# A causal convolution as four accumulated matmuls, and a skip term as a diagonal matmul, in an eight-core state-space layer

**Profile.** The page is one execution under the profiler, slowest core; times in us unless marked ns, Lnnn a source line. Parts: engine busy times, 40 slices in busy tenths (PEclk is TensorE's granted clock), DMA queues, the critical chain, the costliest instruction groups (busy, mean ns, idle before and its releaser), DMA issues.

```text
span 335.4 us, 4148 instructions; the slowest of 8 cores (330.6 to 335.4 us)
## 1 busy us (share of the span) xinstructions
PE 213.3 (64%) x1141; PEld 176.2 (53%) x1141; DVE 264.3 (79%) x770; ACT 117.2 (35%) x291; POOL 152.8 (46%) x193
## 2 busy tenths in 40 slices
PE   0147848987984993599964196983996764304033
PEld 0036627756883972388843075972796554203032
DVE  5185294744899679779999999789968999996986
ACT  1045434577370242452420252151633425003010
POOL 5122374213175449171199434129313933944921
PEclk9999795697997898599589578589587796557555
DMA  3791640026020110101100000000000000000001
GB/s 79 181 191 42 130 122 2 1 59 183 31 53 14 47 36 13 43 5 48 48 0 2 0 0 3 0 0 0 4 0 1 1 2 0 0 1 0 0 0 31
DMA packets 10133, 11.51 MB, mean 34 GB/s; under 512 B 3456, under 2 KB 5696, under 8 KB 10048
## 3 DMA queue, kind: packets, MB, share of 16 engines
q1 hardware_dynamic: 10112, 11.27, 13.8%
HBM read 10.93 MB, written 0.33 MB: 34 GB/s over the span
## 4 chain that ended last, share of the span: by engine, by line
DVE 42%; PE 29%; issue 7%; POOL 3%; ACT 3%; DVEq 0%; ACTq 0%; POOLq 0%
DVE XC L718 6%; PE bank L1488 4%; PE bank L1478 3%; PE bank L1507 3%; PE bank L1517 2%; DVE GB L811 2%; DVE st_t L628 2%; PE bank L1387 2%; PE bank L1332 2%; PE bank L1349 1%; PE bank L1414 1%; DVE YT L799 1%; DVE QWV L651 1%; DVE reg L831 1%; DVE ST L859 1%
## 5 line engine op out<-in xcount | busy, mean ns | idle before, releaser
L488 POOL TENSOR_TENSOR CTE<-ECR,CT 64x512 f32<-64x512 f32 x16 | 22.8, 1423 | 70.8 <-PE bank L1464 40.3
L718 DVE SCALAR_TENSOR_TENSOR XC<-XR,CW,XC 128x256 f32<-128x256 f32 x48 | 36.9, 834 | 2.3 <-ACT XC L1085 2.3
L769 DVE TENSOR_TENSOR_SCAN ES<-DAR,MK 128x512 f32<-128x512 f32 x16 | 25.8, 1610 | 8.1 <-DMA DAR<-decay_rows 8.1
L1556 PE MATMUL bank<-reg,G 128*128 128x128 f32 x64 | 12.2, 368 | 22.7 <-ACT reg L1185 22.7
L1556 PEld LDWEIGHTS bank<-reg,G 128*128 128x128 f32 x64 | 11.5, 277 | 23.4 <-ACT reg L1185 21.9
L1507 PE MATMUL bank<-reg,W 128*128 128x256 f32 x64 | 23.3, 535 | 0.0
L1462 PE MATMUL bank<-MT,XDT 128*64 128x128 f32 x128 | 22.5, 316 | 0.0
L1499 PE MATMUL bank<-MK,reg 128*128 128x128 f32 x16 | 4.7, 411 | 26.3 <-ACT reg L1145 26.1
L1507 PEld LDWEIGHTS bank<-reg,W 128*128 128x128 f32 x64 | 16.7, 273 | 5.1 <-ACT reg L1154 1.2
L526 POOL TENSOR_TENSOR QV<-QV,QM 128x256 f32<-128x256 f32 x5 | 4.2, 840 | 33.0 <-DVE QV L654 33.0
L1464 PE MATMUL bank<-CTE,HS 128*64 128x128 f32 x128 | 19.1, 309 | 0.0
(11 more groups left out here) (223 smaller groups left out, 678.9 us busy)
## 6 DMA issues: line engine op xcount, KB each, us to landing
DAR<-decay_rows SPq DMA_DIRECT2D x16, 256.0 KB, 3.7
ECR<-decay_rows SPq DMA_DIRECT2D x16, 128.0 KB, 4.2
X<-in_tokens_dram SPq DMA_DIRECT2D x4, 256.0 KB, 9.1
reg<-in_pos_dram SPq DMA_DIRECT2D x1, 512.0 KB, 8.8
G<-in_dft_dram SPq DMA_DIRECT2D x1, 512.0 KB, 8.8
W<-in_L_attn_a_mlp_w_dram SPq DMA_DIRECT2D x2, 256.0 KB, 6.9
GI<-in_idft_dram SPq DMA_DIRECT2D x1, 512.0 KB, 7.7
WI<-in_L_attn_a_W_in_dram SPq DMA_DIRECT2D x1, 322.0 KB, 5.1
```

Of the source, the lines that this page charges most:

```text
L488: pool.tensor_tensor(heads(CTE[0:NS, c % 2, :]), heads(ECR[:, c % 4, :]), CT[0:NS, c % 4].unsqueeze(1).broadcast_to((NS, NH, P)), ALU.mult)\
L718: ins = dve.scalar_tensor_tensor(out=dst, in0=XR[:, u, m, k:k + PT], scalar=CW[:, m, k:k + 1], in1=dst, op0=ALU.mult, op1=ALU.add)
L769: dve.tensor_tensor_scan(ES[:, :, :].rearrange("p h t -> p (h t)"), DAR[:, c % 4, :], IDENT4, 0.0, ALU.mult, ALU.add).then_inc(es_ready, 1)
L1556: mm = pe.matmul(DFT_B[n % 3][:, r * P:(r + 1) * P], G[:, s, r, :], N3[:, s, :], start=True, stop=True)
```

**Starting point.**

- measured, median of 3 (lowest to highest): 338.18 us (335.57 to 338.19)
- profiled execution, span of its slowest core: 335.4 us
- DVE busy: 264.3 us, 79%
- PE busy / weight loads: 213.3 us, 64% / 176.2 us
- POOL busy: 152.8 us, 46%
- ACT busy: 117.2 us, 35%
- chain that ended last: DVE 42%, PE 29%, issue 7%

**Reference program.**

```python
x = x + mamba_block(layernorm(x))      # sequence 2048, width 128, two sequences
x = x + mx_ffn(layernorm(x)); x = x + fft_conv(layernorm(x)); x = x + mx_ffn(layernorm(x))

# in the mamba block: DIN=256, 4 heads of 64, state 64, 4 taps
zxbcdt = h @ W_in
z, xBC, dt = zxbcdt[..., :DIN], zxbcdt[..., DIN:DIN + CONV_DIM], zxbcdt[..., DIN + CONV_DIM:]
xBC = silu(causal_depthwise_conv(xBC, conv_w) + conv_b)       # y[t] = sum_k w[k] xBC[t - 3 + k]
xs, Bc, Cc = xBC[..., :DIN], xBC[..., DIN:DIN + DSTATE], xBC[..., DIN + DSTATE:]
# recurrence h = dA*h + dtx (x) B ; y = h . C
y = ys + D_param * xs
y = rmsnorm(y * silu(z), norm_w) @ W_out
```

**Patch.** The taps are multiplied into the x columns of the input projection once, at the start, on VectorE (`fold_taps`). `project` then accumulates four shifted matmuls into PSUM, and ScalarE applies bias and SiLU from there. A diagonal matrix of D is made once (`skip_weights`), and one more matmul for each 128 channels opens the accumulation of `scan`. The gate multiplies PSUM's result with silu(z) directly. `raw`, `conv`, `collect` and their tiles go. The tap load becomes one broadcast of all 384 channels; the loads of D move ahead of the blocks 2 and 3 of x.

```diff
-            row(CWR[:, :], conv_w.rearrange("c k -> (c k)")[DIN * TAPS:]).then_inc(ld_taps, 16)
+            row(CWR[:, :], conv_w.rearrange("c k -> (c k)")).then_inc(ld_taps, 16)
...
-            def conv_step(j, n):
-                u, (k, m) = j % 2, divmod(n, M)
...
-                ins = dve.scalar_tensor_tensor(out=dst, in0=XR[:, u, m, k:k + PT], scalar=CW[:, m, k:k + 1],
-                                               in1=dst, op0=ALU.mult, op1=ALU.add)
...
+            def fold_taps():
+                dve.wait_ge(ld_taps, 16 * N_TAPS)
+                dve.wait_ge(ld_proj, 16 * N_PROJ)
+                taps = CWR[:, :].rearrange("p (c k) -> p k c", k=TAPS)
+                for k in range(TAPS):
+                    ins = dve.tensor_tensor(WXC[:, k, :], taps[:, k, 0:DIN], WI[:, DIN:2 * DIN], ALU.mult)
+                ins.then_inc(wxc_ready, 1)
+
+            def skip_weights():
+                dve.wait_ge(ld_skip, 16 * N_SKIP)
+                dve.wait_ge(ld_ident, 16)
+                for m in range(M):
+                    ins = dve.tensor_scalar(DG[:, m, :], IDENT, DPC[:, m:m + 1], None, ALU.mult)
+                ins.then_inc(dg_ready, 1)
...
             take_moments(0)
             input_norm(0, 1)
             input_rows(0)
+            fold_taps()
             for i in range(1, NBK):
                 take_moments(i)
...
-            def collect(c):
-                (j, e), u = divmod(c, 2), c % 2
-                dve.wait_ge(intra_psum, c + 1)
-                for m in range(M):
-                    ins = dve.scalar_tensor_tensor(out=YT[:, u, m], in0=XC[:, j % 4, m, e * P:(e + 1) * P],
-                                                   scalar=DPC[:, m:m + 1], in1=YA_B[:, m * P:(m + 1) * P],
-                                                   op0=ALU.mult, op1=ALU.add)
-                ins.then_inc(y_ready, 1)
...
-                dve.tensor_tensor(GB[:, i % 2, :, k * P:(k + 1) * P], YT[:, c % 2],
+                dve.tensor_tensor(GB[:, i % 2, :, k * P:(k + 1) * P], YA_B.rearrange("p (m t) -> p m t", t=P),
                                   ZT[:, c // 2 % 4, :, c % 2 * P:(c % 2 + 1) * P], ALU.mult).then_inc(gate_ready, 1)
...
                 if c < C:
                     carry(c)
-                    collect(c)
+                    gate(c)
                 if c + 2 < C:
                     decays(c + 2)
-                if c < C:
-                    gate(c)
...
             def silu_x(j):
-                act.wait_ge(conv_ready, M * (j + 1))
-                act.activation(XC[:, j % 4], XC[:, j % 4], ACT.Silu).then_inc(x_silu, 1)
+                act.wait_ge(x_psum, j + 1)
...
+                for m in range(M):
+                    ins = act.activation(XC[:, j % 4, m], X_B[:, m * PT:(m + 1) * PT], ACT.Silu, bias=CB[:, m:m + 1])
+                ins.then_inc(x_silu, 1)
...
             def project(j):
-                cols = slice(PAD + j * PT, PAD + (j + 1) * PT)
+                pe.wait_ge(wxc_ready, 1)
                 if j >= 1:
-                    pe.wait_ge(raw_ready, j)
+                    pe.wait_ge(x_silu, j)
                     pe.wait_ge(xn_ready, max(j - 1, 1))
                 for m in range(M):
-                    mm = pe.matmul(X_B[:, m * PT:(m + 1) * PT], WI[:, DIN + m * P:DIN + (m + 1) * P], UT[:, cols],
-                                   start=True, stop=True)
+                    for k in range(TAPS):
+                        mm = pe.matmul(X_B[:, m * PT:(m + 1) * PT], WXC[:, k, m * P:(m + 1) * P],
+                                       UT[:, j * PT + k:(j + 1) * PT + k], start=(k == 0), stop=(k == TAPS - 1))
...
             def state(c):
...
-                    pe.wait_ge(y_ready, c)
+                    pe.wait_ge(gate_ready, c)
...
             def scan(c):
...
                 for h in range(0, NH, 2):
+                    pe.matmul(YA_B[:, h // 2 * P:(h // 2 + 1) * P], DG[:, h // 2, :], XC[:, j % 4, h // 2, e * P:(e + 1) * P],
+                              start=True, stop=False)
                     for hh in (h, h + 1):
-                        pe.matmul(y_of(hh), XDT[:, j % 2, e, hh, :], MT[:, c % 3, hh, :], start=True, stop=False)
+                        pe.matmul(y_of(hh), XDT[:, j % 2, e, hh, :], MT[:, c % 3, hh, :], start=False, stop=False)
```

More of the change, by code:

```diff
@@ L78, in build @@
         ZT = sb("ZT", [P, 4, M, PT])
-        XR = sb("XR", [P, 2, M, PAD + PT])
         XC = sb("XC", [P, 4, M, PT])
@@ L92, in build @@
         MT = sb("MT", [P, 3, NH, P])
-        YT = sb("YT", [P, 2, M, P])
         GB = sb("GB", [P, 2, M, BLK])
@@ L137, in build @@
         WI = sb("WI", [P, 2 * DIN + 2 * NS + NH])
-        CW = sb("CW", [P, M, TAPS])
+        WXC = sb("WXC", [P, TAPS, DIN])
+        DG = sb("DG", [P, M, P])
         CB = sb("CB", [P, M + 1])
         CBC = sb("CBC", [NS, 1])
-        CWR = sb("CWR", [P, 2 * NS * TAPS])
+        CWR = sb("CWR", [P, (DIN + 2 * NS) * TAPS])
         WBC = sb("WBC", [P, TAPS, 2 * NS])
@@ L197, in build @@
         ld_x = [sem(f"ld_x{i}") for i in range(NBK)]
-        ld_filter, ld_ident, ld_taps, ld_proj, ld_masks, ld_dft, ld_params, ld_idft = (
-            sem(n) for n in ("ld_filter", "ld_ident", "ld_taps", "ld_proj", "ld_masks", "ld_dft", "ld_params", "ld_idft"))
+        ld_filter, ld_ident, ld_taps, ld_proj, ld_masks, ld_dft, ld_skip, ld_params, ld_idft = (
+            sem(n) for n in ("ld_filter", "ld_ident", "ld_taps", "ld_proj", "ld_masks", "ld_dft", "ld_skip", "ld_params",
+                             "ld_idft"))
         pads_ready, ones_ready = sem("pads_ready"), sem("ones_ready")
@@ L213, in build @@
             sem(n) for n in ("weights_ready", "wq_ready", "wqt_psum", "wdt_ready"))
-        x_psum, bc_psum, z_psum, raw_ready, wbc_ready, z_silu, conv_ready, x_silu, bc_silu, xt_psum, xn_ready = (
-            sem(n) for n in ("x_psum", "bc_psum", "z_psum", "raw_ready", "wbc_ready", "z_silu", "conv_ready", "x_silu",
+        x_psum, bc_psum, z_psum, wbc_ready, wxc_ready, dg_ready, z_silu, x_silu, bc_silu, xt_psum, xn_ready = (
+            sem(n) for n in ("x_psum", "bc_psum", "z_psum", "wbc_ready", "wxc_ready", "dg_ready", "z_silu", "x_silu",
                              "bc_silu", "xt_psum", "xn_ready"))
@@ L218, in build @@
             sem(n) for n in ("wx_ready", "g_psum", "bnt_psum", "bn_ready", "es_ready", "mt_ready"))
-        state_psum, cte_ready, intra_psum, h_ready, y_ready, gate_ready, sq_ready, xb_ready = (
-            sem(n) for n in ("state_psum", "cte_ready", "intra_psum", "h_ready", "y_ready", "gate_ready", "sq_ready",
+        state_psum, cte_ready, intra_psum, h_ready, gate_ready, sq_ready, xb_ready = (
+            sem(n) for n in ("state_psum", "cte_ready", "intra_psum", "h_ready", "gate_ready", "sq_ready",
                              "xb_ready"))
@@ L236, in build @@
             sem(n) for n in ("inv_pool", "inv_dve", "inv_psum", "x3_ready", "stored"))
-        N_FILTER, N_TAPS, N_PROJ, N_PARAMS = 5, 2, 5, 11
+        N_FILTER, N_TAPS, N_PROJ, N_PARAMS, N_SKIP = 5, 1, 5, 9, 2
         GROUPS = ((0, CPB), (CPB, C))
@@ L242, in build @@
         CONV_C = (DIN + NS) // NS
-        CONV_STEPS = PAD * M
         EVEN_ODD = (0, 2, 1, 3)
@@ L383, in _ @@
             load_x(1)
-            sp.dma_start(CW[:, :, :], conv_w.rearrange("(m p) k -> p m k", p=P)[:, 0:M]).then_inc(ld_taps, 16)
-            row(CWR[:, :], conv_w.rearrange("c k -> (c k)")[DIN * TAPS:]).then_inc(ld_taps, 16)
+            row(CWR[:, :], conv_w.rearrange("c k -> (c k)")).then_inc(ld_taps, 16)
             sp.dma_start(CB[:, :], conv_b.rearrange("(m p) -> p m", p=P), allow_slow_non_contiguous=True)\
@@ L390, in _ @@
                 .then_inc(ld_proj, 16)
+            for hh in range(2):
+                src = d_param.rearrange("(m hh) -> hh m", hh=2)[hh:hh + 1, :]
+                sp.dma_start(DPC[hh * HD:(hh + 1) * HD, :], src.broadcast_to((HD, M)),
+                             allow_slow_non_contiguous=True).then_inc(ld_skip, 16)
             for i in range(2, NBK):
@@ L399, in _ @@
             sp.dma_start(PICK[:, :, :], pick.rearrange("p (n i) -> p n i", n=2)).then_inc(ld_dft, 16)
[L401 to L404, removed]
             sp.dma_start(NW[:, :], norm_w.rearrange("(m p) -> p m", p=P), allow_slow_non_contiguous=True)\
@@ L460, in _ @@
             pool.memset(UT[:, 0:PAD], 0.0).then_inc(pads_ready, 1)
-            pool.memset(XR[:, 0, :, 0:PAD], 0.0).then_inc(pads_ready, 1)
             pool.memset(ONES[:, :], 1.0).then_inc(ones_ready, 1)
@@ L546, in _ @@
             pool.wait_ge(ld_proj, 16 * N_PROJ)
-            pool.tensor_tensor(WBC[:, :, :], CWR[:, :].rearrange("p (c k) -> p k c", k=TAPS),
+            taps = CWR[:, :].rearrange("p (c k) -> p k c", k=TAPS)
+            pool.tensor_tensor(WBC[:, :, :], taps[:, :, DIN:],
                                WI[:, 2 * DIN:2 * DIN + 2 * NS].unsqueeze(1).broadcast_to((P, TAPS, 2 * NS)), ALU.mult)\
@@ L706, in group_decays @@
```

(65 more changed lines are left out.)

**Estimate beforehand.** VectorE was taken to bound the scan. With the start even, 18.8 us of convolution plus 4 us of skip term minus 8 us of added matmuls gave 15 us, from 338.2 to 323 us; stated as 322 us, range 311 to 332.

**After the run.** The edit cost 1.8% of the run time.

The changed kernel took 343.29 us (median of 4 runs, 340.44 to 345.15); the kernel before, on the same chip, 337.98 us. The ratio is 1.0181, with a 95% interval of 1.0112 to 1.025: slower by 5 us, where 322 us was forecast. Runs in which the cores of one die ran over 1% longer than those of the other at a lower granted clock are left out of every ratio here: 3 of 4 with the four-tap projection alone and 8 of 12 with the skip term left out were such runs.

The account below looks back on a forecast made before the run.

Parts of the forecast that it names:

- VectorE bounds the scan: In the scan of 16 chunks, VectorE was taken as the limit: busy 74.3 of 80 us, TensorE 54.5.
- a third of 23 us on the chain: In the scan, TensorE's added matmuls were taken as 23 us, with 8 us of them lengthening the chain of waits.
- the longer projection: In the scan, eight matmuls a pair instead of two: about 3 us more a pair, 15 us for five pairs.
- a diagonal pair: In the scan, the diagonal matmuls for the skip term would add some 16 times 0.5 us on TensorE.
- The gain of 22.8 us: VectorE work counted as saved on the chain of waits: 18.8 us of convolution and about 4 us of skip term.
- The convolution's 36.9 us: VectorE time of the convolution's 48 steps, all to be removed; 36 steps, 27.7 us by the mean, sit in the scan.
- the chain's 18.8 us: The convolution's share of the chain of waits, 5.6% of 335.4 us, counted in full as saved.
- The start: Up to about 50 us: added loads, fold and projection against 6.91 us of convolution removed; called even.
- the larger tap load: At the start, the tap broadcast grows from 256 to 768 KB: 3 us more before the loads TensorE waits on.
- The fold: At the start, multiplying the taps into the projection's x columns would cost some 2 us.
- the first projection: At the start, the first projection would cost some 2 us more.
- The side that came true: TensorE takes all 23 us onto the chain and the start loses 4 us: 342 us; slower had chance 0.04.

**Why the prediction was wrong.**

The main cause: the matmuls that the change adds to TensorE are worth about 21 us, and what it takes off VectorE and ScalarE only about 15 us. With one tap of four in the projection and no diagonal matmuls, all else of the change kept, the kernel took 323.9 us, 0.9548 of the kernel before; with them it takes 343.3 us, 1.0181. Among cores with a mean granted clock of at least 0.80 it is the same: 19.1 us added, 15.6 us gained (330.6 us before, 315.0 us without the added matmuls, 334.1 us with them).

- **"VectorE bounds the scan" was half true.** It was read from 120 to 200 us, where VectorE was busy 74.3 of 80 us. From 50 to 115 us TensorE was already busy 55.0 of 65 us and VectorE 44.4 in the kernel before (core 6: us, then busy us of PE, PEld, DVE, ACT and POOL, clock, DMA):

```profile
50.00:115.00 65.00, 55.03 (x321) 45.26 (x321) 44.39 (x84) 33.40 (x66) 26.12 (x23) 0.84 0.19 50
```

  There the added matmuls count whole: chunks 3 to 5, which hold 4.9 us of them, went from 21.2 to 25.7 us, and from 20.8 us where they were left out. Chunks 3 to 6 went from 34.9 to 45.2 us. After the change TensorE is busy 38.4 of 40 us from 120 us on as well, and VectorE waits 44.3 us for the scan's last matmul.
- **The step that failed is "a third of 23 us on the chain".** The added matmuls were taken as 23 us, and only 8 us of them were put on the chain of waits. It measured 21 us, and both the size and the share were too small. The size: the longer projection, taken as 3 us a pair for five pairs, measured 2.6 (1.13 to 3.72 us) at full clock, for six pairs in the scan, and at 0.81 its sixteen records took 4.49 in place of 3.72 us; a diagonal pair, taken as 0.5 us a chunk, measured 1.14 us. It has 128 output channels among matmuls with 64 that had overlapped: cut into half-width pieces, the stretch fell from 2.59 to 1.89 us. For 16 chunks that is 18 us, not 8, so the added work comes to 34 us, not 23. The share: left out of the changed kernel, the diagonals gave back 9.2 us, the three extra taps 15.0 us, both 21.4 us, which is about six tenths of the 34 us and not a third.
- **The gain of 22.8 us was over-sized; it measured about 15 us.** The convolution's 36.9 us held 48 steps with a median of 478 ns, or 22.9 us; the other 14 us were stalls beside POOL: eight steps took over 1 us, and POOL was busy through most of each. The prediction said that some would move, and then counted the chain's 18.8 us with the stalls in it. They moved almost whole: the convolution's 14 us and 7.7 us of the gate's (14.3 to 6.6 us) went, and with the added matmuls left out four other VectorE lines took 21.3 us more than before; in the changed kernel itself they took 13.5 us more. On the changed kernel's slowest core one instruction on 128 x 4 elements shows it; timeline from 198 us:

```profile
198.22 1.25 POOL L485 TENSOR_TENSOR CTE<-ECR,CT 64x512 f32<-64x512 f32 x1
198.37 4.79 DVE L626 SCALAR_TENSOR_TENSOR gtmp<-gvy,rrms 128x4 f32<-128x4 f32 x1
199.44 1.25 POOL L509 TENSOR_TENSOR reg<-X,reg 128x512 f32<-128x512 f32 x1
200.66 1.25 POOL L497 TENSOR_TENSOR VF<-VF 128x512 f32<-128x512 f32 x1
201.88 1.25 POOL L498 TENSOR_TENSOR VF<-VF 128x512 f32<-128x512 f32 x1
```

  It ends at 203.16 us, when POOL's run of four ends at 203.13 us; the shortest of its twelve takes 0.16 us. The Trainium skill, page "SBUF — State Buffer", section "SBUF: two separate sides", describes an exclusive lock on a port pair that VectorE and GpSimd share, for VectorE instructions with two SBUF inputs among others; the rows agree, and the wait went through four POOL instructions, not one. A stall of that kind belongs to POOL's run, not to the instruction that met it.
- **The start was right, called even, but not by its parts.** The first state matmul came at 46.0 in place of 43.0 us, the second at 60.2 in place of 62.4 us. The 3 us of the larger tap load did not show: TensorE's first matmul waited for its loads until 15.02 us, 15.65 us before. The fold took 3.4 us of VectorE and the first projection 6.43 in place of 2.05 us, where some 2 us each were added. That these evened out was partly luck.
- **What nobody priced: the granted clock.** In the scan most cores of the changed kernel were held at 0.81 of full clock, where no core of the kernel before was, and the eight records of the B and C projection took 2.39 in place of 2.00 us. Over its four runs the cores with a mean clock of at least 0.80 took 334.1 us, those below 0.79 339.7 us. So a part of the slowest core's loss goes with the clock, though no run held the clock alone; the rest is there at the higher clock too, since cores of the kernel before at 0.80 or more took 330.6 us.
- **The side that came true was named**: TensorE taking all 23 us onto the chain, 342 us, with 4 chances in 100 for slower. It comes near 343 us partly by luck: by that sentence the gain was 22.8 us, the matmuls cost 23 us and the start lost 4 us; the start did not lose them, and the smaller gain took their place.

Each half alone does no better: the skip term alone as matmuls took 340.4 us (ratio 1.0065), and the convolution alone on TensorE 339.4 us in its one comparable run.

**What to carry to other kernels.**

Before work moves to an engine that is idle on average, read that engine's busy share in every stretch of the pipeline; where it is near full, as from chunk 3 to chunk 5 here, the new work counts whole, whatever the share elsewhere. Price a moved instruction by its median, not its mean: stalls caused by a neighbour engine mostly stay and find the next instruction. A matmul added among half-width ones is worth trying in half-width pieces: here that took 0.70 us off each chunk, though the slowest core did not gain from it. And a time that is the slowest of eight cores should be checked for a clock that gives way under the added load.

**What the runs showed of the hardware.**

- A third value of the granted clock, 0.81, held for 32 us or more, by pairs of cores; matmuls take 2.39/2.00 = 1.2 times as long under it. With the diagonals in halves only cores 2 and 3 of the eight held it, and with the convolution alone on TensorE only cores 0 and 1. With one tap of four and the diagonals kept, no core of the profiled execution had a mean below 0.83; what sets it off was not isolated further.
- Two matmuls of 128 output channels among nine of 64 cost 1.14 us a chunk, the same work in four of 64 channels cost 0.44 us.
- One VectorE instruction on 4 elements a partition waited 4.6 us through four POOL instructions in a row.
